# Attention with routed experts on one core: query and key evictions by halves, value products two units at a visit, and an earlier negation of the row maxima

## The chip, the core and the metric

One NeuronCore of a Trainium2 chip runs the whole kernel. The metric is the device time of one execution in microseconds (us). The engines are TensorE (PE, with its weight loads shown apart as PEld), VectorE (DVE), ScalarE (ACT), GpSimd (POOL) and SyncE (SP), which issues most transfers. PE writes its results to PSUM, which has eight banks of 128x512 float32.

## What is computed

From x (4 batches of 1024 tokens, 128 channels) the reference computes, cut to what matters:

```python
xn = layernorm(x)
q, k, v = (heads(xn @ W + b) for W, b in ((Wq, bq), (Wk, bk), (Wv, bv)))  # 16 heads of 8
attn = q @ k.T / sqrt(8) + alibi            # causal, softmax over keys
a = (softmax(attn) @ v) @ Wo + bo
top2 of 8 experts by xn @ Wr, weights by softmax of the two logits
f = sum over the two: weight * (silu(xn @ Wg) * (xn @ Wu)) @ Wd / sqrt(12)
return x + a + f
```

Everything is float32. Queries and keys are split into three bfloat16 parts so that the products of the scores can be formed from bfloat16 operands.

## The kernel before, in words

**First stage (to about 64 us).** For each batch b, DVE normalises eight tiles of tokens (`normalise`, L1003). PE transposes them (`transpose_tokens`, L1317, banks 0 and 1, two halves of 512 tokens). ACT copies them out (`copy_tokens`, L794). PE then forms queries (`project(b, 0, i)`, L1340, banks 2 and 6 for b of 1 and more), the router's logits (`route`, L1326, bank 0), keys (`project(b, 1, i)`, banks 0 and 1) and values (`value`, L1349, banks 2 and 6 again), i being the half. ACT evicts queries and keys in `take_later(b, s)` (L810 to L824; s = 0 queries, 1 keys): it waits for both halves, then writes both as float32 (`full`), then both as bfloat16 (`split`), 4 instructions of 128x512. Values wait for the queries' eviction, since they take the same banks, and the next batch's transposes wait for the keys' eviction. `copy_logits` (L798) empties bank 0 of the logits, for which the keys' projection waits. POOL splits what was evicted (`split_later`, L665 to L674), and SP stores the parts to memory and loads them back by groups. In batch 1, ACT also computes standard deviations (L789) and loads the table of the exponential (L868) between the copy of the logits and the eviction.

PE's order of this stage is the generator `later_pieces` (L1370): 6 pieces of batch 1 ahead, and then one piece after every second chunk of group 0 (L1470 to L1475): chunk 0, values (1, 0), chunks 1 and 2, transposes (2, 0), chunks 3 and 4, values (1, 1), chunks 5 and 6, transposes (2, 1), chunks 7 and 8, queries (2, 0) with logits, and so on to batch 3.

**Main stage (about 64 to 491 us).** There are 16 groups g, each four heads of one batch. The scores of a group are formed twice: once with queries on the partitions, for the row maxima (a *chunk*, L1400, 38 of them; DVE takes each one's maximum, L1159 with the causal bias or L1164 without), and once with keys on the partitions, with the negated maxima as three more rows of `qs` (a *score*, L1429, 38 of them; ACT takes the exponential, L888). Chunks of group g + 1 are formed beside the scores of group g. In step i of group g, PE issues chunk i of group g + 1, score i + 3 of group g, and then those value products (`products(g, u)`, L1447, bank 6, four heads side by side in strips of 32 columns) that `PRODUCTS_AT` (L129) puts at i. A group has 12 units u; units 0 to 3 are 512, 384, 256 and 128 columns wide, 4 to 7 are 512, 8 to 11 again 512 to 128. Units 4 to 7 of the chunks (11 to 26) are plain 512 wide reductions.

What sets the order around the change:
- Chunks take four banks in turn (`TURN_BANKS`, L58). A transposition of the maxima (L1411) takes a turn of its own, after chunk 1 (half 1 of the group) and after chunk 18 (half 0 of the next one). So chunk 14 waits for the read of chunk 10, chunk 19 for that of chunk 16, chunk 21 for that of chunk 18, chunk 23 for that of 19 and chunk 31 for that of 27.
- Scores take three banks in turn (`SCORE_BANKS`), so score j waits for the exponential j - 3.
- The exponentials of unit u wait for the products of unit u - 4 (four buffers `prob`, L886), products of unit 4 wait for the copy `take_out(g, 0)` (L879), which ACT does after exponential 18.
- POOL zeroes the upper triangle of the first 128 columns of a diagonal unit (L744) once its exponentials are done. The products of that unit wait for it.
- The maxima's way: ACT negates them (`negate_maxima`, L856; half 1 after exponential 4, half 0 of the next group after exponential 21), POOL splits them (`split_maxima`, L692 to L699; half 1 behind the triangle of unit 0, which waits for exponential 3), SP places them in `qs` (L513), and score 11 (unit 4) in step 8 waits for half 1.
- DVE has other work between the chunks: steps of the routing at `ROUTING_AT` in groups 0 to 5, and in groups 6, 10 and 14 the division of the attention by its sums (`divide`, L1185) in steps 14, 17, 20 and 23. In group 15 there are no chunks.

**Last stage (491 us to the end).** 71 tiles of routed tokens go through the experts (L1538, L1548), PE-bound. The change does not touch it.

Of the kernel before, what the change touches and what calls it, by code (L numbers as in the profile page):

```python
# [25 lines left out]
PARTS = 3  # L26
# [99 lines left out]

PRODUCTS_AT = (5, 7, 10, 14, 18, 23, 27, 31, 37, 37, 37, 40)  # L129
LATE_MAXIMA, EARLY_MAXIMA = 1, 18  # L130


# [89 lines left out]
def build(nc, x, Wq, bq, Wk, bk, Wv, bv, Wo, bo, Wr, Wg, Wu, Wd, out):  # L222
# [10 lines left out]
    with ctx:  # L233
# [3 lines left out]
        def sem(name):  # L237
            return ctx.enter_context(nc.semaphore(name))

        def sems(name, n=2):  # L240
            return [sem(f"{name}{i}") for i in range(n)]
# [14 lines left out]
        full = [[weights[:, at:at + T] for at in (5 * T, 6 * T)], xb[0:2]]  # L256
# [4 lines left out]
        split = [a.bitcast(bf16).rearrange("p (s i t) -> p s i t", s=2, i=PARTS)  # L261
                 for a in (weights[:, 9 * T:12 * T], attn[:, T:4 * T])]
# [68 lines left out]
        s_rest, s_part2, s_part3 = [sems("s_" + n) for n in ("rest", "part2", "part3")]  # L331
        s_q_first, s_k_first = sems("s_q_first"), sems("s_k_first")
        s_split = [[None] + sems(f"s_split{i}_", B - 1) for i in range(2)]
        s_var, s_std, s_ln, s_xn, s_xt_ps, s_xt, s_qk_ps, s_qk, s_v_ps, s_v, s_lg_ps, s_lg = [
            sem("s_" + n) for n in ("var", "std", "ln", "xn", "xt_ps", "xt", "qk_ps", "qk", "v_ps", "v",
                                    "lg_ps", "lg")]
# [37 lines left out]
        STORED = ((2 * PARTS - 1) * 16, PARTS * 16)  # L374
# [25 lines left out]
        def banks_of(b, what):  # L400

            wide, narrow = ((0, 1), (2, 3), (4, 5), (6, 7)), ((0, 1), (2, 6), (0, 1), (2, 6))
            return (wide if b == 0 else narrow)[what]
# [374 lines left out]
        def _(act):  # L778
# [7 lines left out]
            def deviations(k, lo, hi):  # L786

                act.wait_ge(s_var, k + 1)
                nc.scalar.activation(stat[2][:, lo * BT:hi * BT], stat[1][:, lo * BT:hi * BT], ACT.Sqrt).then_inc(s_std, 1)  # L789

            def copy_tokens(b):
                for i in range(2):
                    act.wait_ge(s_xt_ps, 2 * b + i + 1)
                    nc.scalar.copy(xt[b % 2][:, i * HALF:(i + 1) * HALF], ps[:, i, :]).then_inc(s_xt, 1)  # L794

            def copy_logits(b):
                act.wait_ge(s_lg_ps, b + 1)
                nc.scalar.copy(logits[:, b * BT * E:(b + 1) * BT * E], ps[:, 0, 0:BT * E]).then_inc(s_lg, 1)  # L798
# [10 lines left out]

            def take_later(b, s):  # L810

                act.wait_ge(s_qk_ps, 4 * b + 2 * s + 2)
                if b >= 2:
                    act.wait_ge(s_rest[s], b)
                if b == 2:
                    for hf in range(2):
                        act.wait_ge((s_q_first, s_k_first)[s][hf], (5, PARTS)[s] * 16)
                if b == 3:
                    act.wait_ge(s_split[s][1], STORED[s])
                for dst in (full[b % 2][s], split[b % 2][:, s, 0, :]):  # L820
                    for i, bank in enumerate(banks_of(b, 1 + s)):
                        last = nc.scalar.activation(dst[:, i * HALF:(i + 1) * HALF], ps[:, bank, :], ACT.Identity,
                                                    bias=affine[s][0], scale=affine[s][1])
                    last.then_inc(s_qk, 1)  # L824

            def take_values(b):
                dst = vall[:, b * T:(b + 1) * T].rearrange("p (g j c) -> p j g c", g=NHG, j=BT)
                for i, bank in enumerate(banks_of(b, 3)):
                    act.wait_ge(s_v_ps, 2 * b + i + 1)
                    nc.scalar.copy(dst[:, 4 * i:4 * i + 4], ps[:, bank, :].rearrange("p (j g c) -> p j g c", j=4, g=NHG)  # L830
                                   ).then_inc(s_v, 1)
# [19 lines left out]
            def negate_maxima(g, hf):  # L851

                act.wait_ge(s_chunk, filled("maxima", g, hf))
                if g:
                    act.wait_ge(s_mt, 2 * g + hf - 1)
                nc.scalar.mul(negated[hf][:, :], ps[0:HG * QT, bank_of("maxima", g, hf), 0:P], -1.0  # L856
                              ).then_inc(s_negated, 1)

            for b in range(1, B):
                if b > 1:  # L860
                    take_values(b - 1)
                if b == 3:
                    negate_maxima(0, 0)
                copy_tokens(b)
                copy_logits(b)
                if b == 1:
                    deviations(2, 2, B)
                    nc.scalar.activation(warm[:, 1:2], warm[:, 0:1], ACT.Exp).then_inc(s_warm, 1)  # L868
                for s in range(2):
                    take_later(b, s)  # L870
            take_values(B - 1)


# [7 lines left out]
            def exponentials(g, j):  # L881

                u, h, heads = SCORES[j]
                n = HALF - prob_unit(u)[2]
                if h == 0 and (g or u >= PROBS):
                    act.wait_ge(s_pv, g * UNITS + u - PROBS + 1)  # L886
                act.wait_ge(s_score, g * FILLS + j + 1)
                nc.scalar.activation(prob[u % PROBS][:, h:h + heads, 0:n],  # L888
                                     ps[:, score_bank(g, j), 0:heads * n].rearrange("p (c t) -> p c t", c=heads),
                                     ACT.Exp).then_inc(s_exp, 1)  # L890

            for g in range(G):
                for j in range(FILLS):
                    exponentials(g, j)
                    if (g, j) == (COUNT_GROUP, COUNT_AT):
                        act.wait_ge(s_gap, 1)
                        nc.scalar.activation(rs[:, 4, :], rs[:, 3, :], ACT.Exp).then_inc(s_gap_exp, 1)
                    if j == 4:
                        negate_maxima(g, 1)
                    if j == 5 and g:  # L900
                        take_out(g - 1, 1)
                    if j == 18:
                        take_out(g, 0)
                    if j == 21 and g + 1 < G:
                        negate_maxima(g + 1, 0)
# [26 lines left out]
            for n in range(NT // QT):  # L932
                act.wait_ge(s_fin, n + 1)
                b, hf = divmod(n, 2)
# [369 lines left out]
        def _(pe):  # L1304
# [186 lines left out]
            for g in range(G):  # L1491
                ahead = g + 1 < G
                for i in range(FILLS):
# [13 lines left out]
                    for u in range(UNITS):  # L1507
                        if PRODUCTS_AT[u] == i + FILLS and g:
                            products(g - 1, u)
                        if PRODUCTS_AT[u] == i:  # L1510
                            products(g, u)
# [3 lines left out]
            for u in range(UNITS):  # L1515
                if PRODUCTS_AT[u] >= FILLS:
                    products(G - 1, u)
# [68 lines left out]
```

## Time and profile before

| what | us |
|---|---|
| three runs | 710.8, 709.75, 708.32; median 709.75 |
| the profiled execution, its own time | 708.52 |
| its span, first to last instruction | 706.8 |
| PE, DVE, ACT, POOL busy | 669.9 (95%), 567.5 (80%), 421.9 (60%), 307.4 (43%) |
| mean granted TensorE clock | 0.981 |
| the chain that ended last | PE 79%, DVE 7%, DMA 4%, issue 3%, ACT 3%, POOL 3% |

The profiled execution took 1.7 us more than its span. Busy times of matmuls overlap each other, and their ends are modelled, so for PE the distance from one start to the next says more than the duration. A line of the timeline gives start, duration, engine, line, operation, tiles, number of instructions merged into it, and in brackets how long the engine sat idle before it and who ended that.

### The profile page before, as it was taken

What the parts mean: (1) busy time and instruction counts of PE and PEld (TensorE: products, weight loads), DVE (VectorE), ACT (ScalarE), POOL (GpSimd) and SP (SyncE); (2) the same over time, 40 slices, a digit from 0 to 9 for tenths busy, and PEclk for the clock granted to TensorE, in tenths of its full rate; (3) what the DMA queues carried; (4) which work ended last, traced back from release to release, by engine and by line L of the source; (5) the groups of instructions that cost most, each with busy time, mean ns of one, the idle gap of its engine ahead of it and who ended that gap; (6) DMA issues with size and microseconds to landing.
All of it is one profiled execution on the core that took longest, in us unless ns stands there. A gap on an engine that the chain in (4) does not pass through costs nothing.

```text
span 706.8 us, 17621 instructions
## 1 busy us (share of the span) xinstructions
PE 669.9 (95%) x5588; PEld 416.0 (59%) x5589; DVE 567.5 (80%) x1785; ACT 421.9 (60%) x877; POOL 307.4 (43%) x446
## 2 busy tenths in 40 slices
PE   8789999999999999999999999999999999999970
PEld 6565344344344344344344344346999999999960
DVE  7888999999998999999999999963766666666636
ACT  4546777777777777777777777786333333333320
POOL 2262563563233565565565564531333333333330
PEclk9899999999999999999999999999999999999995
DMA  9651663563644433455443345222522222222219
GB/s 209 184 160 48 141 142 87 185 138 89 199 114 119 130 119 104 128 154 138 124 121 100 115 118 133 91 96 48 116 47 48 54 46 49 50 51 49 48 39 349
DMA packets 115108, 79.14 MB, mean 112 GB/s; under 512 B 59696, under 2 KB 99120, under 8 KB 114912
## 3 DMA queue, kind: packets, MB, share of 16 engines
q1 hardware_dynamic: 108368, 65.00, 36.4%
q0 software_dynamic: 4608, 9.71, 4.2%
q10 hardware_dynamic: 2064, 3.58, 1.7%
q8 instruction: 36, 0.59, 0.4%
q14 instruction: 32, 0.26, 0.1%
HBM read 45.00 MB, written 32.84 MB: 110 GB/s over the span
## 4 chain that ended last, share of the span: by engine, by line
PE 79%; DVE 7%; DMA 4%; issue 3%; ACT 3%; POOL 3%; SPq 1%; POOLq 0%; DVEq 0%; ACTq 0%
PE ps L1538 18%; PE ps L1447 17%; PE ps L1400 17%; PE ps L1429 14%; PE ps L1548 9%; DVE junk L1159 2%; DMA qs<-mt 2%; DMA xn_all<-routed 2%; POOL prob_sb L744 1%; ACT prob_sb L888 1%; PE ps L1340 1%; PE ps L1461 1%; DVE mx L1164 1%; PE ps L1349 1%; DVE prob_sb L965 1%
## 5 line engine op out<-in xcount | busy, mean ns | idle before, releaser
L888 ACT ACTIVATE prob_sb<-ps 128x512 f32<-128x512 f32 (+1 forms) x608 | 306.2, 577 | 106.4 <-PE ps L1429 80.3
L1159 DVE CUSTOM_DVE_ANT_0 junk<-ps,causal_sb 128x256 bf16<-128x256 f32 (+3 forms) x512 | 219.9, 484 | 27.8 <-PE ps L1400 24.6
L1429 PE MATMUL ps<-qs,ks 103*128 103x128 bf16 (+4 forms) x1152 | 224.3, 273 | 2.3 <-DMA qs<-mt 1.4
L1400 PE MATMUL ps<-ks,qs 75*128 75x512 bf16 (+3 forms) x768 | 223.9, 329 | 1.3 <-ACT row_x L856 0.6
L1164 DVE TENSOR_REDUCE mx<-ps 128x1 f32<-128x512 f32 x256 | 158.6, 680 | 5.3 <-PE ps L1400 4.8
L1447 PE MATMUL ps<-prob_sb,vs 128*32 128x512 f32 (+3 forms) x1536 | 156.8, 496 | 0.1
L744 POOL TENSOR_SCALAR_AFFINE_SELECT prob_sb<-prob_sb 128x512 f32<-128x512 f32 x128 | 80.1, 638 | 174.7 <-ACT prob_sb L888 174.7
L1400 PEld LDWEIGHTS ps<-ks,qs 75*128 75x128 bf16 x768 | 70.3, 98 | 123.7 <-DVE mx L1164 44.5
L1429 PEld LDWEIGHTS ps<-qs,ks 78*128 78x128 bf16 (+1 forms) x1152 | 101.0, 98 | 64.3 <-ACT prob_sb L888 9.6
L1538 PE MATMUL ps<-row_out_all,qs 128*128 128x128 f32 x1136 | 138.4, 275 | 0.0
L1538 PEld LDWEIGHTS ps<-row_out_all,qs 128*128 128x128 f32 x1136 | 132.5, 192 | 0.2 <-issue 0.2
L771 POOL DMA_INDIRECT routed<-row_out_all,y_idx x71 | 68.7, 967 | 126.7 <-DVE y_idx L1278 103.5
L1267 DVE TENSOR_TENSOR prob_sb<-ps,prob_sb 128x512 f32<-128x512 f32 x71 | 49.1, 692 | 64.7 <-ACT prob_sb L913 46.8
L919 ACT ACTIVATE row_out_all<-ps,row_meta 128x128 f32<-128x128 f32 x71 | 26.1, 367 | 88.2 <-PE ps L1548 88.2
L1548 PE MATMUL ps<-weights,prob_sb 128*128 x568 | 75.1, 275 | 0.0
L724 POOL DMA_INDIRECT slots<-xn_all,slot_of x64 | 63.5, 993 | 16.0 <-issue 15.5
L1548 PEld LDWEIGHTS ps<-weights,prob_sb 128*128 128x128 f32 x568 | 69.1, 192 | 0.2 <-issue 0.2
L1447 PEld LDWEIGHTS ps<-prob_sb,vs 128*32 128x32 f32 x1536 | 33.6, 108 | 51.6 <-issue 28.3
L913 ACT ACTIVATE prob_sb<-ps 128x512 f32<-128x512 f32 x71 | 42.4, 597 | 35.7 <-PE ps L1538 35.7
L1197 DVE COPY qs<-weights 128x1024 f32 x71 | 49.1, 693 | 6.1 <-issue 1.9
L1206 DVE STREAM_TRANSPOSE row_out_all<-row_x 128x128 f32<-128x128 f32 x71 | 21.3, 301 | 0.0
L1159 DVE DVE_READ_ACCUMULATOR2_ANT mx<- 128x1 f32 x256 | 21.0, 82 | 0.0
(147 smaller groups left out, 389.8 us busy)
## 6 DMA issues: line engine op xcount, KB each, us to landing
qs<-q_split SPq DMA_DIRECT2D x96, 96.0 KB
ks<-k_split SPq DMA_DIRECT2D x96, 96.0 KB
results<-ot SPq DMA_DIRECT2D x32, 256.0 KB, 2.4
slots<-padrow SPq DMA_DIRECT2D x9, 520.0 KB, 7.8
row_x<-slots SPq DMA_DIRECT2D x144, 32.0 KB
q_split<-attn SPq DMA_DIRECT2D x10, 256.0 KB, 3.1
weights<-in_L_ffn_Wg SPq DMA_DIRECT2D x8, 256.0 KB, 3.0
weights<-in_L_ffn_Wu SPq DMA_DIRECT2D x8, 256.0 KB, 3.5
```

The source lines that it names most:

```text
L724: pool.indirect_dma_start(slots[:, :], bass.IndirectOffsetOnAxis(ap=slot_of[:, n, r:r + 1], axis=0), xn[:, n, :], None).then_inc(s_scatter ...
L744: nc.gpsimd.affine_select(out=first, in_=first, compare_op=ALU.is_ge, fill=0.0, base=0, pattern=[[0, HG], [1, P]], channel_multiplier=-1). ...
L771: pool.indirect_dma_start(routed[:, :], bass.IndirectOffsetOnAxis(ap=y_idx[s % 4][:, :], axis=0), y_out[s % 2][:, :], None).then_inc(s_rou ...
L888: nc.scalar.activation(prob[u % PROBS][:, h:h + heads, 0:n], ps[:, score_bank(g, j), 0:heads * n].rearrange("p (c t) -> p c t", c=heads), ...
L1159: ins = nc.vector.tensor_tensor_reduce(out=junk[bank][:, k * n:(k + 1) * n], in0=src, in1=causal_sb[:, HALF - n:HALF], scale=1.0, scalar=N ...
L1164: ins = nc.vector.tensor_reduce(dst[:, at:at + 1], src, AX.X, ALU.max)
L1197: nc.vector.tensor_copy(wgu[s % 2][:, :].rearrange("p (w x) -> p w x", w=2), both[:, :, bass.ds(e * HID, HID)]).then_inc(s_wgu, 1)
L1400: last = nc.tensor.matmul(ps[:, bank_of("chunk", g, i), k * n:(k + 1) * n], qs[g % 2][0:ROW_MAX, qt // QT, h + k, (qt % QT) * P:(qt % QT + ...
L1429: last = nc.tensor.matmul(ps[:, score_bank(g, j), k * n + lo - q0:k * n + hi - q0], ks[g % 2][0:rows, kt // QT, h + k, (kt % QT) * P:(kt % ...
L1447: last = nc.tensor.matmul(ps[32 * h:32 * h + 32, 6, q0:HALF], vs[g % 2][:, kt, h, :], prob[u % PROBS][:, h, 0:HALF - q0],  start=(kt == 0) ...
L1538: last = nc.tensor.matmul(ps[:, 2 * w + s % 2, j * P:(j + 1) * P], wgu[s % 2][:, at:at + P], row_t[s % 2][:, :], start=True, stop=True)
L1548: last = nc.tensor.matmul(ps[:, 6 + s % 2, 0:C], hid[s % 2][:, j * P:(j + 1) * P], wd_sb[:, bass.ds(e * HID + j * C, C)], start=(j == 0), ...
```

## The change

`take_later` evicts by halves: it waits for one half, writes its float32 and its bfloat16 form, and then goes to the next; the number of signals stays the same. The copy of the logits moves from ahead of the eviction to behind its first half. In batch 1 the queries' eviction moves ahead of the standard deviations and the table load. The products of units 2, 4 and 6 move to the steps of units 3, 5 and 7 (step 10 to 14, 18 to 23, 27 to 31). The negation of half 1 moves from behind exponential 4 to behind exponential 2.

```diff
-PRODUCTS_AT = (5, 7, 10, 14, 18, 23, 27, 31, 37, 37, 37, 40)
+PRODUCTS_AT = (5, 7, 14, 14, 23, 23, 31, 31, 37, 37, 37, 40)
...
             def take_later(b, s):
 
-                act.wait_ge(s_qk_ps, 4 * b + 2 * s + 2)
-                if b >= 2:
-                    act.wait_ge(s_rest[s], b)
-                if b == 2:
-                    for hf in range(2):
-                        act.wait_ge((s_q_first, s_k_first)[s][hf], (5, PARTS)[s] * 16)
-                if b == 3:
-                    act.wait_ge(s_split[s][1], STORED[s])
-                for dst in (full[b % 2][s], split[b % 2][:, s, 0, :]):
-                    for i, bank in enumerate(banks_of(b, 1 + s)):
+                for i, bank in enumerate(banks_of(b, 1 + s)):
+                    act.wait_ge(s_qk_ps, 4 * b + 2 * s + 1 + i)
+                    if i == 0:
+                        if b >= 2:
+                            act.wait_ge(s_rest[s], b)
+                        if b == 2:
+                            for hf in range(2):
+                                act.wait_ge((s_q_first, s_k_first)[s][hf], (5, PARTS)[s] * 16)
+                        if b == 3:
+                            act.wait_ge(s_split[s][1], STORED[s])
+                    for dst in (full[b % 2][s], split[b % 2][:, s, 0, :]):
                         last = nc.scalar.activation(dst[:, i * HALF:(i + 1) * HALF], ps[:, bank, :], ACT.Identity,
                                                     bias=affine[s][0], scale=affine[s][1])
                     last.then_inc(s_qk, 1)
+                    if s == 0 and i == 0:
+                        copy_logits(b)
...
                 copy_tokens(b)
-                copy_logits(b)
+                take_later(b, 0)
                 if b == 1:
                     deviations(2, 2, B)
                     nc.scalar.activation(warm[:, 1:2], warm[:, 0:1], ACT.Exp).then_inc(s_warm, 1)
-                for s in range(2):
-                    take_later(b, s)
+                take_later(b, 1)
             take_values(B - 1)
...
-                    if j == 4:
+                    if j == 2:
                         negate_maxima(g, 1)
```

## Rows read from the trace of the kernel before

**Rows 1.** Busy time by stretch: start:end, length, engines, granted clock, DMA share, GB/s.

```profile
285.00:301.00 16.00, 16.00 (x113) 6.19 (x112) 15.07 (x42) 12.56 (x26) 9.72 (x15) 1.00 0.51 143
232.00:248.00 16.00, 15.84 (x108) 5.82 (x108) 15.58 (x41) 12.62 (x26) 9.21 (x13) 1.00 0.45 136
```

**Rows 2.** Timeline of the first stage, 25 to 50 us.

```profile
26.78 0.21 ACT L798 COPY logits<-ps 128x64 f32<-128x64 f32 x1 [3.76 <-PE ps L1326]
...
29.80 1.25 ACT L822 ACTIVATE weights<-ps,bias_q_scaled 128x512 f32<-128x512 f32 x2
...
32.25 2.08 PE L1349 MATMUL ps<-wv_sb,attn 128*128 128x128 f32 x8 [3.00 <-ACT attn L822]
...
34.97 1.06 PE L1317 MATMUL ps<-ident,xn_all 128*128 128x128 f32 x4
...
39.97 1.12 PE L1340 MATMUL ps<-weights,wq_sb 128*128 128x512 f32 x2 [0.51 <-ACT weights L794]
...
41.22 2.12 POOL L670 TENSOR_TENSOR weights<-weights,attn 128x1024 f32<-128x1024 f32 x1 [13.82 <-DVE xn_all L1003]
...
49.38 0.63 PE L1317 MATMUL ps<-ident,xn_all 128*128 128x128 f32 x4 [0.84 <-ACT weights L822]
```

**Rows 3.** Busy time by stretch, as rows 1, where PE's clock fell and before it rose.

```profile
31.00:32.00 1.00, 0.00 (x0) 0.00 (x0) 1.00 (x4) 1.00 (x3) 0.00 (x0) 0.59 0.04 5
...
37.00:38.00 1.00, 1.00 (x6) 1.00 (x6) 0.68 (x4) 0.00 (x0) 0.00 (x0) 0.50 0.60 191
```

**Rows 4.** Timeline of PE in group 8: visits of unit 3 and of unit 5.

```profile
288.70 0.43 PE L1447 MATMUL ps<-prob_sb,vs 128*32 128x128 f32 x8
289.06 0.39 PE L1400 MATMUL ps<-ks,qs 75*128 75x512 bf16 x1
...
293.77 0.38 PE L1400 MATMUL ps<-ks,qs 75*128 75x512 bf16 x1
293.99 0.38 PE L1429 MATMUL ps<-qs,ks 78*128 78x512 bf16 x1
294.30 1.07 PE L1447 MATMUL ps<-prob_sb,vs 128*32 128x512 f32 x8
295.30 0.39 PE L1400 MATMUL ps<-ks,qs 75*128 75x512 bf16 x1
```

**Rows 5.** Timeline of PE in group 5: the visit of units 8 to 10.

```profile
223.32 2.14 PE L1447 MATMUL ps<-prob_sb,vs 128*32 128x512 f32 x24
...
225.40 0.39 PE L1400 MATMUL ps<-ks,qs 75*128 75x512 bf16 x1
```

**Rows 6.** Timeline of group 8: DVE's reads of chunks 11 to 23.

```profile
287.51 8.01 DVE L1164 TENSOR_REDUCE mx<-ps 128x1 f32<-128x512 f32 x13
```

**Rows 7.** Timeline of group 6: reads of chunks 18 to 20 on DVE.

```profile
239.53 1.87 DVE L1164 TENSOR_REDUCE mx<-ps 128x1 f32<-128x512 f32 x3
```

**Rows 8.** Timeline of PE in group 6: chunk 21.

```profile
240.26 0.39 PE L1400 MATMUL ps<-ks,qs 75*128 75x512 bf16 x1
```

**Rows 9.** Timeline of group 8, steps 1 to 8: the way of the maxima.

```profile
280.01 0.27 PE L1411 MATMUL ps<-ident,mx_all 128*16 128x128 f32 x1
...
280.49 0.63 POOL L744 TENSOR_SCALAR_AFFINE_SELECT prob_sb<-prob_sb 128x512 f32<-128x512 f32 x1 [0.59 <-ACT prob_sb L888]
...
280.69 0.25 ACT L856 ACTIVATE row_x<-ps 16x128 f32<-16x128 f32 x1
...
281.08 0.28 POOL L692 CAST mt<-row_x 16x128 bf16<-16x128 f32 x1
...
282.29 0.42 POOL L699 TENSOR_TENSOR mt<-row_x,mt 16x128 bf16<-16x128 f32 x1
...
285.08 0.38 PE L1429 MATMUL ps<-qs,ks 78*128 78x512 bf16 x1
```

**Rows 10.** DMA issues of the page: the last number is us from issue to landing.

```profile
qs<-mt SPq DMA_DIRECT2D x96, 4.0 KB, 1.7
```

**Rows 11.** Who waited for whom: us in total, times, longest.

```profile
PEld ps L1429 <- DMA qs<-mt: 3.2, 5, 0.9
```

## The prediction

> **What bounds the kernel now.** The chain of waits is PE for 79% of the span, so I looked first at how tightly PE is packed in a group, then at what runs just behind it. From score 11 to chunk 32 of an ordinary group PE never pauses, but DVE is busy 15.07 of 16 us; in a group with the division DVE is busy 15.58 of 16 [rows 1]. So the main stage has two engines near their limit, four PSUM banks apart. In the first stage the timeline shows the opposite: engines wait for one another. ACT sits 3.76 us idle and then copies the logits; the queries of batch 1 are evicted only from 29.80 on, behind the standard deviations and the table load; PE waits 3.00 us for them until 32.25 [rows 2].
>
> **Part 1, evictions by halves (first stage).** The queries of batch 1 fit into ACT's idle 3.76 us: half 0 (two instructions, 1.25 us) ahead of the logits at 26.78, half 1 behind them, done near 28.1, when the standard deviations come due anyway. The keys then start at 29.80 in the queries' place and end at 32.2, where the queries ended. The values (1, 0) go from 32.25 to about 29.2, and the transposes (2, 0), which wait for the keys, from 34.97 to 32.25: 2.7 us [rows 2].
>
> More follows from the clock. After 2 us of idle it was 0.59 and then 0.50 until 38 [rows 3], so values, chunks and transposes ran at 1.2 GHz. Now the longest idle stretch is from about 30.6 to 32.25, 1.65 us. If the clock stays at 2.4 GHz, transposes (0.45), chunks 3 and 4 (0.45), values (0.9), chunks 5 and 6, transposes (0.8), and ACT's copies (0.9) put the queries (2, 0) at 35.8 and not at 39.97 [rows 2]: 4.2 us. If it falls all the same, the gain is 2.9. I take 4.0, as the idle is shorter than the one that cost the clock. Behind it, DVE's normalisation of batch 3, and with it POOL's splitting at 41.22, move up by 4.0 too, so they don't take the stall's place. Then the wait of 0.84 for the keys of batch 2 at 49.38 goes [rows 2], as only two of the four instructions now follow the second half. The later logits cost nothing: PE reaches the keys' projection two chunks later. Sum: **-4.8** (ends -5.5 and -3.0).
>
> **Part 2, products two units at a visit.** A visit costs 0.36 for 128 columns (288.70 to 289.06) and 1.00 for 512 (294.30 to 295.30) [rows 4], so 0.213 per 128 columns and 0.147 besides; three units of nine such pieces should take 2.07 and take 2.08 [rows 5]. Before a visit stands 0.31 from the score's start, where 0.22 lies between a chunk and its score [rows 4]: 0.09 more. A merged visit saves 0.235, three of them in each of 16 groups 11.3 us, if PE alone were the limit. The Trainium skill says as much (TensorEngine Tiling (Array Packing), Key Properties): a change of the tiling mode drains the engine. The trace agrees with a price per visit, and by that rule alone this part would give -11.
>
> But DVE reads a 512 chunk every 0.60 us (thirteen in 8.01) [rows 6], and PE without visits makes one every 0.44. Before, a visit of 1.0 stood after each four or five steps and DVE kept level. Now steps 15 to 23 have none. Chunk 21 waits for the read of chunk 18, which ends at 287.51 + 7 x 0.60 + 0.68 = 292.4 [rows 6] whatever PE does, as DVE has been reading without a pause; that this wait binds when PE is early is shown in group 6, where the read ends at 239.53 + 0.67 = 240.20 and chunk 21 starts at 240.26 [rows 7, 8]. From 292.45, two steps (0.88), the score and the opening (0.53) and 0.147 + 8 x 0.213 = 1.85 for units 4 and 5 put chunk 24 at 295.71, 0.41 later than 295.30 [rows 4]. During the long visit DVE runs dry by some 0.8. Steps 24 to 31 give 0.23 back. An ordinary group loses **0.18**.
> - Groups 0 to 4 have routing work on DVE. The same sum gives +0.49 at chunk 24 and, since chunk 31 then waits for the read of 27, +0.33 at chunk 32.
> - Groups 6, 10, 14: DVE has nothing spare [rows 1]. Chunk 31 comes when it came before, and the visit behind it is 0.85 longer: +0.83.
> - Group 15 has no chunks; ACT and PE about share it: 0.
>
> Sum: 7 x 0.18 + 5 x 0.33 + 3 x 0.83 = **+5.4** (ends -11.3, if DVE never bound, and +8, if each of 15 groups lost half a us).
>
> **Part 3, earlier negation.** It should bring the maxima sooner to score 11. In rows 9 the split (281.08) starts when POOL's triangle ends, 280.49 + 0.63, and not with the negation, over by 280.94 [rows 9]. So nothing is gained. And ACT now waits, between exponentials 2 and 3, for the transposition that PE starts at 280.01 and that is readable by about 280.33 (estimate: its 0.27 and a little). Exponential 3 ran from 279.82 (it takes 0.60 and ended at 280.42, just before the triangle); now it starts near 280.5, **0.68 later**, and triangle, split, placement and landing move with it [rows 9]. Queued behind it on ACT are exponentials 4 and 5, for whose banks scores 7 and 8 wait; they are just in time.
> In an ordinary group the last part lands at 282.71 + 0.1 + 1.7 = 284.5, against 285.08 for score 11 [rows 9, 10]: 0.1 to 0.2 of the shift shows, and DVE, the nearer limit there, hides it: 0.03. PE's loader waits for this landing five times now, 3.2 us in all [rows 11]; I find nothing to spare in groups 0, 2, 6, 10, 14 and 15. There the shift counts: 3 x 0.66 in 6, 10, 14; in group 2, with one more ACT instruction ahead, 0.55 of 0.9; 0.35 in group 15; group 0 is hidden by DVE. Sum: 2.0 + 0.55 + 0.35 + 0.3 = **+3.2** (ends -0.5 and +6, each group's full shift for half of them).
>
> **The sum.** -4.8 + 5.4 + 3.2 = +3.8 us. The profiled execution took 708.52, so 712.3 by its scale; the median of the runs is 1.2 above it, so I give 713.5. About 2 us (0.3%) is what a measurement can tell from no change.
>
> **Rivals.**
> - *DVE catches up in time* (0.15). For: DVE idles 5% in an ordinary group, and the steps after 31 are light for it. Against: the delay falls on PE, which has no slack to return. If ordinary groups broke even and the landings hid half, 1.5 + 0.5 remain as costs: 707. This ends on the other side; it decides at chunk 24, if that comes by 295.3.
> - *PE is the only limit* (0.07). The visits' 11.3 are saved in full: -4.8 - 11.3 + 3.2, 697. The chunk 21 of group 6 speaks against it.
> - *The parts cancel* (0.13): within 2 us of 709.75.
> - *The first stage gives back its gain* (0.10): the clock falls at 31 and the stores hold up the splitting; -1.5 + 8.6, 717.
> - *As forecast* (0.55), the negation doing nothing that it is for.
>
> A second rule bears on this. The Trainium skill (Perfetto Trace Analysis, Optimization Strategy) reads the same gap repeating on an engine that should be full as a sign of too few PSUM buffers. Here PE has almost no such gap yet; by my sum the change makes one, at chunks 19 to 22.
>
> Faster by over 0.3%: 0.22; within: 0.13; slower: 0.65. The range, 707.0 to 717.5, takes in the forecast, the catch-up, the cancelling and most of the loss of the first gain.
>
> **What would show it.** After: values (1, 0) at 29 to 30, queries (2, 0) at 35.8 with a clock of 1.00 between 32 and 38, the first exponential 4 to 5 us earlier. In an ordinary group: PE loader waits on DVE before chunks 19 to 22, DVE idle about 0.8 before chunk 24, score 11 to chunk 32 not shorter. ACT idle about 0.6 before each negation of half 1, the triangle of unit 0 0.7 later, and more waits on the landing of `qs<-mt`. I am wrong if an ordinary group is shorter than now from its first chunk to the next group's, or if the triangle does not move.

## The result, and the profile after

| kernel | median us | runs | ratio to before |
|---|---|---|---|
| before, same comparison | 710.27 | 708.32 to 711.59, 4 runs | |
| changed | 725.1 | 717.77 to 733.19, 4 runs | 1.0177 [1.0095, 1.0258] |
| before, second comparison | 709.04 | 706.52 to 714.28, 17 runs | |
| changed, second comparison | 722.8 | 716.81 to 726.79, 6 runs | 1.0176 [1.0142, 1.0209] |

The change costs 12.5 us (0.0176 x 709), three times the +3.8 of the forecast, and its executions lie much further apart than those of before. The ratios leave out the execution of 733.19 us as a slow one, over 1.5% above the fastest of its kernel. That one is the first profiled (span 731.4); from its page, the line of busy times and the line of the granted clock in 40 slices (tenths, 9 is full), and behind them the same two lines of the second profiled execution (726.79 us, span 725.0):

```profile
PE 684.4 (94%) x5588; PEld 420.3 (57%) x5589; DVE 567.0 (78%) x1785; ACT 418.7 (57%) x877; POOL 309.0 (42%) x446
...
PEclk9799999999999899999899999989999999999995
...
PE 678.2 (94%) x5588; PEld 416.4 (57%) x5589; DVE 567.1 (78%) x1785; ACT 418.7 (58%) x877; POOL 309.0 (43%) x446
...
PEclk9999999999999899999899999899999999999995
```

PE is busy for 14.5 us longer than before in the first, 8.3 in the second, with the same matmuls. The lines of the clock say why. In the first a slice is 18.3 us; the clock is down in the second slice, and in the 14th, 20th and 27th, which begin at 238, 347 and 475 us, in groups 6, 10 and 14. The second execution has the same three falls and none in the first stage. The clock by stretches, in the first execution, columns as in [rows 1]:

```profile
24.00:26.00 2.00, 1.09 (x8) 0.86 (x8) 1.93 (x5) 0.91 (x2) 0.00 (x0) 0.95 0.50 163
26.00:28.00 2.00, 1.78 (x2) 0.84 (x3) 1.93 (x5) 0.16 (x1) 0.00 (x0) 0.50 0.49 141
28.00:32.00 4.00, 4.00 (x15) 2.88 (x13) 3.16 (x15) 1.26 (x2) 2.31 (x4) 0.50 0.90 258
32.00:36.00 4.00, 3.70 (x9) 2.28 (x10) 0.99 (x6) 2.73 (x5) 0.00 (x0) 0.50 0.44 139
...
245.00:246.00 1.00, 0.49 (x2) 0.20 (x3) 1.00 (x3) 1.00 (x3) 0.85 (x1) 1.00 0.20 67
246.00:248.00 2.00, 1.48 (x6) 0.38 (x5) 2.00 (x5) 1.46 (x4) 1.45 (x4) 0.92 0.10 33
248.00:250.00 2.00, 2.00 (x5) 0.46 (x3) 2.00 (x5) 1.19 (x2) 0.35 (x1) 0.50 0.04 6
250.00:252.00 2.00, 2.00 (x13) 0.60 (x16) 1.51 (x3) 0.60 (x1) 0.00 (x0) 0.50 0.59 207
252.00:254.00 2.00, 2.00 (x9) 0.13 (x2) 0.00 (x0) 0.00 (x0) 0.00 (x0) 0.50 0.72 211
```

The first four rows answer to [rows 3]: in this execution the clock fell at about 26 us, before the stretch where the change has its gain. The others answer to the second of [rows 1]: in group 6 the clock fell near 248 and stayed at 0.50 (1.2 of 2.4 GHz) for some 7 us. Ahead of the fall PE was busy for 0.49 us of one and 1.48 of two. Two lines of DVE and three of PE in the same group show what it stood for:

```profile
246.23 0.61 DVE L1187 TENSOR_TENSOR attn<-attn,padrow 128x256 f32<-128x256 f32 x1
246.77 1.87 DVE L1166 TENSOR_REDUCE mx<-ps 128x1 f32<-128x512 f32 x3
```
```profile
247.50 0.48 PE L1402 MATMUL ps<-ks,qs 75*128 75x512 bf16 x1 [0.52 <-DVE mx L1166]
...
250.04 3.64 PE L1449 MATMUL ps<-prob_sb,vs 128*32 128x512 f32 x16
```

DVE reads three chunks, multiplies 0.61 us for the division, reads three. PE waits 0.52 for the read of a bank, forms two steps, then visits units 4 and 5 for 3.64 us at 1.2 GHz, where at 2.4 GHz the same visit takes 1.93. DVE has nothing to read meanwhile.

An ordinary group loses far less. PE in group 8 (answers to [rows 4]) and DVE (answers to [rows 6]):

```profile
300.12 0.86 PE L1449 MATMUL ps<-prob_sb,vs 128*32 128x256 f32 x16
300.91 0.39 PE L1402 MATMUL ps<-ks,qs 75*128 75x512 bf16 x1
...
303.18 0.39 PE L1402 MATMUL ps<-ks,qs 75*128 75x512 bf16 x1 [0.23 <-DVE mx L1166]
...
304.37 0.39 PE L1402 MATMUL ps<-ks,qs 75*128 75x512 bf16 x1
...
305.78 1.93 PE L1449 MATMUL ps<-prob_sb,vs 128*32 128x512 f32 x16
307.64 0.39 PE L1402 MATMUL ps<-ks,qs 75*128 75x512 bf16 x1
```
```profile
299.45 7.86 DVE L1166 TENSOR_REDUCE mx<-ps 128x1 f32<-128x512 f32 x13
308.07 1.89 DVE L1166 TENSOR_REDUCE mx<-ps 128x1 f32<-128x512 f32 x3 [0.76 <-PE ps L1402]
```

Between the visit of units 2 and 3 (300.12) and that of 4 and 5 (305.78) the chunks first follow each other as PE can, and from 303.18 each 0.60 us as DVE reads; then DVE stands idle 0.76 us during the long visit. That is the mechanism of the forecast. The way of the maxima in group 8 (answers to [rows 9]):

```profile
291.71 0.27 PE L1413 MATMUL ps<-ident,mx_all 128*16 128x128 f32 x1
...
292.02 0.27 ACT L859 ACTIVATE row_x<-ps 16x128 f32<-16x128 f32 x1 [0.52 <-PE ps L1413]
...
292.84 0.63 POOL L744 TENSOR_SCALAR_AFFINE_SELECT prob_sb<-prob_sb 128x512 f32<-128x512 f32 x1 [1.24 <-ACT prob_sb L890]
...
293.41 0.56 ACT L881 COPY ot<-ps 128x512 f32<-128x512 f32 x1
293.42 0.28 POOL L692 CAST mt<-row_x 16x128 bf16<-16x128 f32 x1
...
294.12 0.64 PE L1449 MATMUL ps<-prob_sb,vs 128*32 128x512 f32 x4 [0.15 <-ACT ot L881]
```

ACT stands 0.52 us ahead of the negation (292.02), and the triangle (292.84) follows step 0's chunk by 1.97 us, where it was 1.32 before: 0.65 later. The last row is new: PE's products of unit 0 wait 0.15 us for the copy `take_out` of the former group (L881, start 293.41), which stands behind exponential 5.

Where the time went, by starts of chunks in the profiled executions (a group lasts from its first chunk to the next group's, group 14 to the first exponential of group 15):

| stretch, us | before | halves alone | pairs alone | negation alone | changed, again |
|---|---|---|---|---|---|
| first chunk at | 28.87 | 34.96 | 29.09 | 35.56 | 30.30 |
| first score at | 64.03 | 63.84 | 64.67 | 65.98 | 60.00 |
| groups 0 to 4 | 134.32 | 134.70 | 136.53 | 136.08 | 138.36 |
| 5, 7, 8, 9, 11, 12, 13 | 184.73 | 184.74 | 186.99 | 186.60 | 188.63 |
| 6, 10, 14 | 81.20 | 81.42 | 86.63 | 83.02 | 94.48 |
| group 15 | 26.39 | 26.38 | 26.71 | 26.71 | 27.05 |
| the rest | 215.46 | 215.55 | 215.49 | 214.94 | 215.81 |
| span | 706.8 | 707.3 | 717.7 | 714.0 | 725.0 |

The last column minus the first: -4.0, +4.0, +3.9, +13.3, +0.7, +0.4 and nothing else: 18.2. So three groups of sixteen hold most of the loss of this execution. Two readings need care. This execution is the slowest of its six (726.79, median 722.8), so its falls weigh more in the table than in the median. And the first chunk came at 34.4 to 37.1 us in 6 of the 14 profiled executions of this study and at 28.8 to 30.3 in the other 8, with and without the change, so medians over several executions mix both.

### The profile page after: what moved, and what is told of

It is laid out like the page before. It is cut to its first block, busy times and chain, and to the rows that moved or that the text cites. A ratio compares the mean times of both kernels' runs of the same rounds, so it can differ in the third digit from the quotient of the medians.

```text
span 731.4 us, 17621 instructions
## 1 busy us (share of the span) xinstructions
PE 684.4 (94%) x5588; PEld 420.3 (57%) x5589; DVE 567.0 (78%) x1785; ACT 418.7 (57%) x877; POOL 309.0 (42%) x446
## 4 chain that ended last, share of the span: by engine, by line
PE 66%; DVE 17%; DMA 5%; ACT 4%; issue 4%; POOL 3%; SPq 1%; POOLq 0%; ACTq 0%; DVEq 0%
PE ps L1540 17%; PE ps L1449 14%; PE ps L1402 11%; PE ps L1431 9%; PE ps L1550 9%; DVE mx L1166 8%; DVE junk L1161 5%; ACT prob_sb L890 3%; PE ps L1342 2%; DMA qs<-mt 2%; DMA xn_all<-routed 2%; DMA weights<-in_L_attn_x 2%; POOL prob_sb L744 1%; PE ps L1463 1%; PE ps L1351 1%
## 5 line engine op out<-in xcount | busy, mean ns | idle before, releaser
L890 ACT ACTIVATE prob_sb<-ps 128x512 f32<-128x512 f32 (+1 forms) x608 | 301.1, 580 | 124.7 <-PE ps L1431 100.4
L1402 PE MATMUL ps<-ks,qs 75*128 75x512 bf16 (+3 forms) x768 | 226.4, 332 | 7.3 <-DVE mx L1166 4.9
L1431 PE MATMUL ps<-qs,ks 103*128 103x128 bf16 (+4 forms) x1152 | 227.7, 276 | 4.9 <-DMA qs<-mt 3.7
L1449 PE MATMUL ps<-prob_sb,vs 128*32 128x512 f32 (+3 forms) x1536 | 152.0, 507 | 2.2 <-ACT ot L881 1.2
L1431 PEld LDWEIGHTS ps<-qs,ks 78*128 78x128 bf16 (+1 forms) x1152 | 96.4, 98 | 74.7 <-ACT prob_sb L890 23.5
L1449 PEld LDWEIGHTS ps<-prob_sb,vs 128*32 128x32 f32 x1536 | 39.6, 110 | 68.0 <-issue 38.2
L1161 DVE DVE_READ_ACCUMULATOR2_ANT mx_late<- 128x1 f32 x256 | 21.0, 82 | 0.0
```

The costliest lines, as they stand in the source:

```text
L890: nc.scalar.activation(prob[u % PROBS][:, h:h + heads, 0:n], ps[:, score_bank(g, j), 0:heads * n].rearrange("p (c t) -> p c t", c=heads), ...
L1161: ins = nc.vector.tensor_tensor_reduce(out=junk[bank][:, k * n:(k + 1) * n], in0=src, in1=causal_sb[:, HALF - n:HALF], scale=1.0, scalar=N ...
L1402: last = nc.tensor.matmul(ps[:, bank_of("chunk", g, i), k * n:(k + 1) * n], qs[g % 2][0:ROW_MAX, qt // QT, h + k, (qt % QT) * P:(qt % QT + ...
L1431: last = nc.tensor.matmul(ps[:, score_bank(g, j), k * n + lo - q0:k * n + hi - q0], ks[g % 2][0:rows, kt // QT, h + k, (kt % QT) * P:(kt % ...
L1449: last = nc.tensor.matmul(ps[32 * h:32 * h + 32, 6, q0:HALF], vs[g % 2][:, kt, h, :], prob[u % PROBS][:, h, 0:HALF - q0],  start=(kt == 0) ...
```

## The experiments

All against the kernel before on the same chip, times over before by ratio times its median (709.04 for the first four, 709.0 for the next, 709.48 for the last).

### The three parts, each alone

Halves alone: the diff of `take_later` and the order of its calls, nothing else.

> Only the evictions by halves (with the logits' copy behind the first half); products and negation as before. The theory: this part does what the forecast said, -4.8 us, since the 0.84 and the 3.00 us that PE waited go, and PE's clock stays at its higher level while it does. From the changed kernel's trace, in which batch loads landed 3 us late, the stretch from the first chunk to the first score shrank from 35.16 to 28.88 us, so up to -6. Rival: halves themselves bring the later first chunk (37.09 against 28.87), and this alone is slower by 2 us or more.

Measured: 705.47 us, ratio 0.9950 [0.9926, 0.9974], -3.5.

Pairs alone:

```diff
-PRODUCTS_AT = (5, 7, 10, 14, 18, 23, 27, 31, 37, 37, 37, 40)
+PRODUCTS_AT = (5, 7, 14, 14, 23, 23, 31, 31, 37, 37, 37, 40)
```

> Only PRODUCTS_AT changed. The theory: this carries the loss. 12 groups lose about 0.4 each (5 us), and in groups 6, 10 and 14 PE waits for DVE's division long enough that the granted clock falls to 0.50 for the paired visit: about 4 us each, 12 in all; together +15 to +19. Rival (the forecast's own sum): +5.4, with the falls of the clock due to the negation or to the shifted first stage.

Measured: 721.39 us, 1.0181 [1.0145, 1.0217], +12.8.

Negation alone:

```diff
-                    if j == 4:
+                    if j == 2:
                         negate_maxima(g, 1)
```

> Only the negation of half 1 moved from exponential 4 to 2. The theory: +1 to +3.2: the triangle of unit 0 starts 0.68 later in every group, ordinary groups hide it behind DVE, groups 2, 6, 10, 14 and 15 show it. Rival: nothing, within 1 us, as DVE hides it everywhere; second rival: it brings the clock's fall in groups 6, 10, 14 and costs over 8.

Measured: 715.22 us, 1.0075 [1.0056, 1.0093], +5.3.

The changed kernel again, in the same comparison:

> The changed kernel once more, for the spread of its runs (717.8 to 733.2 so far) and a second trace. If the falls of the clock in groups 6, 10 and 14 belong to the change, they are in this trace too, whatever the first stage did; if they are chance, some of the three groups last 28 to 29 us instead of 32.

Measured: 722.8 us, +12.5 [10.1, 14.8]. The parts add up to 14.6, so they hardly act on each other in the median. Within pairs alone the trace has both outcomes side by side, group 6 (240 to 246) and group 14 (456 to 462):

```profile
240.00:242.00 2.00, 1.39 (x7) 0.23 (x5) 2.00 (x5) 1.90 (x5) 1.58 (x2) 1.00 0.20 67
242.00:244.00 2.00, 1.47 (x7) 0.51 (x7) 2.00 (x4) 1.43 (x3) 1.76 (x5) 1.00 0.11 35
244.00:246.00 2.00, 2.00 (x19) 0.52 (x17) 2.00 (x5) 1.34 (x3) 0.00 (x0) 1.00 0.13 44
...
456.00:458.00 2.00, 1.53 (x7) 0.48 (x5) 2.00 (x4) 2.00 (x5) 0.97 (x1) 1.00 0.19 67
458.00:460.00 2.00, 1.33 (x5) 0.34 (x6) 2.00 (x5) 1.79 (x5) 1.14 (x3) 0.99 0.00 0
460.00:462.00 2.00, 2.00 (x6) 0.59 (x4) 2.00 (x4) 0.89 (x3) 0.64 (x2) 0.50 0.02 4
```

PE's busy time ahead is much the same, 1.39 and 1.47 of 2 us there, 1.53 and 1.33 here. In group 6 the clock held and the group took 27.81 us; in group 14 it fell and the group took 30.52 (before: 27.49 and 26.31). With the negation on top it fell in all three groups, in both profiled executions of the changed kernel.

These groups hold two costs that can be told apart. From chunk 15 to chunk 24 they took 6.73 us before; in pairs alone 7.79 and 7.80 where the clock held (groups 6 and 10) and 10.73 where it fell (group 14). So the waits for DVE cost 1.06 a group, and a fall costs another 2.9. Chunks 7 to 14 of these groups take anything from 5.4 to 6.6 us, and differ without merges too (5.80 to 6.26 within the run with halves and the negation behind exponential 3), so some tenths between whole groups tell nothing.

How often the clock fell in executions without a profile is not shown, but the mean granted clock of each is on record. The profiled execution of 726.79 us has 0.972, which makes 2 x (1 - 0.972) x 725 = 41 us at 0.50: three falls of nearly 7 us and the last 20 us of the span, where PE has no work and every execution profiled here is at 0.50. The one of 716.81 has 0.983, so 24 us (an estimate, as the clock is given to three digits), of which again 20 belong to the end: at most one fall, worth 2.9, and it is still 7.8 us slower than before. So the waits alone cost more than the forecast, and the number of falls sets most of the distance from 717 to 727.

### Is it the clock, and what brings it down

Single visits again in groups 6, 10 and 14 of the changed kernel:

```diff
-                        if PRODUCTS_AT[u] == i:
+                        if (SINGLE_AT if g in (6, 10, 14) else PRODUCTS_AT)[u] == i:
```

> The changed kernel, but in groups 6, 10 and 14 alone (those in which VectorE divides the values) the value products keep the steps that they had before. Theory (the granted clock falls there because the merged visits leave TensorE idle ahead of them): these groups took 31.8 to 32.0 us from first piece to first piece in the changed kernel, 27.4 before, and the sooner negation adds some 0.4, so they take 27.8 to 28.2 with the clock at full speed throughout, and the whole is 3 x 3.9 = 11.7 us shorter than the changed kernel, about 711 beside 709 for the kernel before. Rival (something else of the change, the sooner negation or the stage ahead, brings the clock down): the clock still falls in these groups and the time stays near 723.

Measured: 714.92 us, 1.0090 [1.0062, 1.0119], +6.4. The groups took 27.87, 27.68 and 27.13 us, as expected, with no fall in them. The whole came out 4 us above the expected 711: that number took the price of three falls off a median in which not every execution has three. (The profiled execution, 720.8, is the slowest here: its clock fell early, with the first chunk at 36.40, and once more in group 15, where it was 0.67 on average from 484 to 488 us.) The merged visits in three groups cost 6 us in the median (+12.5 less +6.4), and 12 where the clock fell in all three (94.48 less 82.68).

Merged visits everywhere, but PE given work where it waited:

```diff
-                for k in range(heads):
+                for k in [*range(heads)] * (2 if g in (7, 11, 15) and 17 <= i <= 22 else 1):
```

> The changed kernel with its merged visits everywhere, but at steps 17 to 22 of groups 6, 10 and 14 every piece of the first pass is multiplied twice into its bank (the same numbers), so that TensorE works where it waited for VectorE; about 6 x 0.25 = 1.5 us more matmuls in each of three groups. Theory (the fall of the clock is TensorE's own idleness, and VectorE's division alone costs about 1 us a group): the clock stays up, pieces 19 to 24 take 5.0 to 5.5 us and not 7.9, groups 6, 10 and 14 take 28.5 to 29.3 us each and not 31.8, and the whole is 7 to 10 us shorter than the changed kernel, 713 to 716. Rival (the wait for VectorE is the cost and the clock only goes with it): nothing is gained, 722 to 727, as the doubled pieces can only add.

Measured: 719.36 us, 1.0145 [1.0121, 1.0169], +10.3, so 2.2 less than the changed kernel's 12.5, and the two intervals overlap. The trace is clearer. Group 6 of this run, busy time by stretch:

```profile
241.00:242.00 1.00, 0.76 (x5) 0.20 (x3) 1.00 (x3) 1.00 (x3) 0.88 (x1) 1.00 0.20 67
242.00:243.00 1.00, 1.00 (x6) 0.36 (x5) 1.00 (x3) 0.63 (x3) 0.56 (x1) 1.00 0.20 67
243.00:244.00 1.00, 0.74 (x4) 0.21 (x3) 1.00 (x2) 0.89 (x2) 0.81 (x3) 1.00 0.00 0
244.00:245.00 1.00, 1.00 (x7) 0.45 (x5) 1.00 (x3) 0.58 (x2) 0.42 (x1) 1.00 0.02 4
```

The same chunks, the same DVE, the same long visit, 18 matmuls more in three groups, and the clock is 1.00 throughout the main stage: the groups took 29.26, 28.63 and 27.80 us, where the changed kernel took 31.80, 31.85 and 30.83. More work on PE made them 2.5 to 3.2 us shorter. From chunk 15 to 24 each took 8.23 us: 6.73 with single visits, 1.06 for DVE's pace, and 0.44 that the doubled chunks cost; with the fall the changed kernel takes 10.78 to 10.85. This is one profiled execution, and pairs alone kept the clock in two of three groups without any help; but the mean clocks of the others go the same way: 0.976 to 0.986 in these five, 0.970 to 0.983 in the nine of the changed kernel that the ratios count. The median gained less than the 7 to 10 expected since that price, too, was read from an execution with three falls; where the clock hardly falls there is nothing to gain (fastest 717.06 here, 716.81 of the changed kernel).

The division moved out of the stretch without visits:

```diff
-DIVIDED_AT = (14, 17, 20, 23)
+DIVIDED_AT = (7, 24, 29, 33)
```

> The changed kernel as it is, merged visits and all, but VectorE's four multiplications of groups 6, 10 and 14 stand at steps 7, 24, 29 and 33 instead of 14, 17, 20 and 23: stretches in which VectorE was idle for 0.2 to 0.5 of a microsecond in the kernel before. Theory (the clock fell because TensorE waited for a VectorE that had 0.62 us of division more in the stretch of the merged visit of units 4 and 5): no fall of the clock in these groups, 27.0 to 27.9 us each as in an ordinary group of the changed kernel (26.8) plus what of the division does not fit, and the whole near 714, where the run with single visits in these groups came out 5.9 above the kernel before. Rival (the merged visit alone brings the clock down wherever a group has anything more to do): a fall remains and the time stays over 719.

Measured: 718.25 us, 1.0116 [1.0062, 1.017], +8.2, 713.66 to 722.33. The profiled execution (span 713.2, against 725.0 for the changed kernel, both with an early first chunk) has groups 6, 10 and 14 at 27.81, 27.95 and 27.28 us and no fall in any. By the trace the theory holds. The median lies 4 above the expected 714, between two groups of executions: 713.66, 714.26 and 714.99, with mean clocks of 0.984 to 0.987, are where the theory has them, and 721.51, 721.84 and 722.33, with 0.974 to 0.977, are where the rival has them. No profile shows where the clock fell in the latter. The profiled execution also shows a fall that I had not looked for, in group 15, where there are no chunks:

```profile
476.00:480.00 4.00, 3.38 (x24) 1.03 (x23) 3.38 (x3) 3.54 (x7) 0.27 (x1) 0.88 0.11 40
480.00:484.00 4.00, 4.00 (x22) 3.24 (x21) 3.15 (x5) 3.09 (x7) 0.00 (x0) 0.70 0.31 81
```

Group 15 took 28.16 us there and 27.05 in the changed kernel, so a fall also came outside these three groups, and cost 1.1 us.

### Which merge costs

```diff
-PRODUCTS_AT = (5, 7, 10, 14, 18, 23, 27, 31, 37, 37, 37, 40)
+PRODUCTS_AT = (5, 7, 14, 14, 18, 23, 31, 31, 37, 37, 37, 40)
```

> The kernel before with the products of units 2 and 3 at step 14 and of units 6 and 7 at step 31, but units 4 and 5 at 18 and 23 as before. Theory (by the pieces' times in the run with all pairs, only the pair 4 and 5 costs: pieces 15 to 24 take 6.72 us instead of 6.24 in an ordinary group and 7.8 to 10.7 instead of 6.73 in groups 6, 10 and 14; pieces 8 to 15 take 0.08 less and 24 to 32 0.13 less in ordinary groups, more in groups 0 to 4): summed over the groups -0.7 us, 707.5 to 709.5 beside 709 for the kernel before. Rival (each merge costs its share of what all three cost, 12.8 us): two thirds of that, 716 to 718.

Measured: 710.56 us, 1.0024 [1.0010, 1.0038], +1.7: between theory and rival, much nearer the theory. Ordinary groups took 26.09 us for 26.28, so these two merges do save there, 0.19 a group. What I had wrong is groups 6, 10 and 14: 84.07 us in sum for 81.20. With units 6 and 7 merged the steps to chunk 31 wait for DVE, which has the division to catch up with: chunks 24 to 31 took 6.37 to 6.39 us for 5.50 to 5.52, near the 0.83 that the forecast had for these groups, and chunks 15 to 23 took 0.23 longer.

### The negation's cost

The negation as in the change, and `take_out` one exponential sooner:

```diff
-                    if j == 4:
+                    if j == 2:
                         negate_maxima(g, 1)
-                    if j == 5 and g:
+                    if j == 4 and g:
                         take_out(g - 1, 1)
```

> The kernel before with the negation of the maxima ahead of exponential 3 (as in the change) and the copy of the former group's second half of values, for which the products of unit 0 wait, one exponential sooner as well, behind exponential 4. Theory (0.23 us a group of the negation's cost was that copy, pushed later by the negation): steps 3 to 6 go back from 2.45 to about 2.22 us, and of the 5.3 us that the sooner negation alone cost some 2 are left, 710 to 712. Rival 1 (the negation costs by the time that it takes from ScalarE, wherever the copy stands): 714 to 716 as with the negation alone. Rival 2: the copy now waits itself for the last products of the former group, and ScalarE stands for it ahead of exponential 5: 715 or more.

Measured: 715.92 us, 1.0097 [1.0078, 1.0115], +6.9: my theory of this run fell. Group 8:

```profile
285.25 0.56 ACT L879 COPY ot<-ps 128x512 f32<-128x512 f32 x1
...
285.71 1.69 ACT L888 ACTIVATE prob_sb<-ps 128x384 f32<-128x384 f32 x4
...
286.24 0.40 PE L1429 MATMUL ps<-qs,ks 103*128 103x128 bf16 x4 [0.32 <-ACT prob_sb L888]
...
286.57 1.07 PE L1447 MATMUL ps<-prob_sb,vs 128*32 128x512 f32 x8
```

Now exponential 5 stands behind the copy (285.25, 0.56 long), starts at 285.71, and score 8 (286.24) waits 0.32 us for it, as it needs its bank. Chunks 3 to 6 took 2.71 us; 2.45 with the negation alone, 2.22 before. So the copy is not at the wrong place. ACT has lost time in front of exponential 3, and whatever stands last among exponentials 3 to 5 and the copy passes it on to PE. ACT's wait ahead of the negation is there in the run with the negation alone (us, times), and not before:

```profile
  PE ps L1411: 7.6, 14
```

That leaves ACT's wait as the cause, which the next run tests from the other side.

Evictions by halves, and the negation behind exponential 3:

```diff
-                    if j == 4:
+                    if j == 3:
                         negate_maxima(g, 1)
```

> Evictions by halves alone, and the second negation of every group one exponential sooner, behind exponential 3, not two as in the change. Theory (what the sooner negation cost was ScalarE's wait for the transposed maxima, 0.52 us ahead of exponential 3, which the products of unit 0 and score 8 get through the later exponentials; behind exponential 3 the transposed maxima are just there): no cost, the time of the halves alone, 705 to 706, perhaps 0 to 1 less. Rival (a negation ahead of any of the exponentials 3 to 5 costs what the change's did, 5.3 us, as it holds up the copy behind exponential 5): 708 to 711.

Measured: 705.18 us, 0.9934 [0.9901, 0.9966], -4.7, the time of the halves alone (705.47) within the intervals, with the groups' times those of before (ordinary 184.80 for 184.73, groups 6, 10 and 14 81.28 for 81.20, chunks 3 to 6 at 2.22). ACT's wait ahead of the negation is all but gone:

```profile
  PE ps L1413: 0.2, 1
```

Behind exponential 3 the negation is free; ahead of it, it costs 5.3 us. The maxima's transposition isn't readable sooner, and that decides.

### A kernel that beats both

Halves, and the division moved, the rest as before:

> Evictions of queries and keys by halves alone, with value products and negation as in the kernel before, and the division at steps 7, 24, 29 and 33. Theory (in the kernel before groups 6, 10 and 14 took 27.4 to 27.5 us where their neighbours took 26.3, and most of this is the division in the stretch in which VectorE had no idle time): three groups at 26.4 to 26.9, 1.5 to 3.3 us less than the 3.5 that the halves alone gave, 702 to 704. Rival (the rows for the division land too late for step 7, or the division costs its time wherever it stands): 705 to 708.

Measured: 703.38 us, 0.9919 [0.9883, 0.9955], -5.7. Groups 6, 10 and 14 took 79.78 us for 81.20, and where the second of [rows 1], from 6.6 us after the first chunk of group 6 on, had PE busy for 15.84 of 16 us and DVE for 15.58, the same stretch now has PE full:

```profile
227.00:243.00 16.00, 16.00 (x114) 6.27 (x113) 15.46 (x43) 12.57 (x26) 9.57 (x14) 1.00 0.45 134
```

The first stage of this execution, in which the first chunk came at 28.93, shows what part 1 of the change gives undisturbed. Clock by stretch, answering to [rows 3]:

```profile
28.00:30.00 2.00, 2.00 (x12) 1.32 (x11) 1.46 (x8) 1.97 (x5) 0.00 (x0) 1.00 0.90 272
30.00:32.00 2.00, 0.64 (x4) 0.14 (x3) 2.00 (x9) 2.00 (x4) 0.00 (x0) 1.00 0.39 118
32.00:34.00 2.00, 1.59 (x13) 1.49 (x14) 2.00 (x7) 0.75 (x2) 0.00 (x0) 1.00 0.51 157
34.00:36.00 2.00, 1.50 (x13) 1.04 (x12) 2.00 (x10) 1.56 (x3) 0.00 (x0) 1.00 0.44 118
36.00:38.00 2.00, 2.00 (x13) 1.50 (x14) 2.00 (x8) 0.87 (x2) 0.65 (x1) 1.00 0.74 217
```

and PE (answers to [rows 2]):

```profile
29.15 1.05 PE L1351 MATMUL ps<-wv_sb,attn 128*128 128x128 f32 x8
...
32.41 0.63 PE L1319 MATMUL ps<-ident,xn_all 128*128 128x128 f32 x4 [1.77 <-ACT attn L823]
...
35.97 1.12 PE L1342 MATMUL ps<-weights,wq_sb 128*128 128x512 f32 x2 [0.50 <-ACT weights L794]
```

Values (1, 0) at 29.15 for 32.25, transposes (2, 0) at 32.41 for 34.97, queries (2, 0) at 35.97 for 39.97. The first score came at 58.64 for 64.03, 5.4 sooner. In the changed kernel's own profiled execution x landed late, which DVE shows:

```profile
11.31 1.65 DVE L967 BATCH_NORM_STATS2 prob_sb<-weights 128x6 f32<-128x128 f32 x8 [0.86 <-DMA weights<-in_L_attn_x]
```

PE idled behind that, its clock was 0.50 from 26 us on, the first chunk came at 37.09, and the first score at 65.97.

With two merges in groups 5, 7, 8, 9, 11, 12, 13 and 15:

> Evictions by halves, the division at steps 7, 24, 29 and 33, and in groups 5, 7, 8, 9, 11, 12, 13 and 15 the products of units 2 and 3 at step 14 and of units 6 and 7 at step 31, with units 4 and 5 alone as before; groups 0 to 4, 6, 10 and 14 keep single visits. Theory (ordinary groups of the run with two pairs took 26.09 us beside 26.28): 8 x 0.19 = 1.5 us less than halves with the moved division, 701 to 702.5. Rival (as in the run with two pairs, where nothing was left of it): no difference from that run.

Measured: 703.33 us, 0.9905 [0.9874, 0.9936], -6.7. Ordinary groups took 26.09 us as expected, but the median is that of the run before it and the ratio 1.0 us lower, with intervals that overlap: whether the 1.5 us are there can't be told. Both versions beat the kernel before and the changed one.

## Why the prediction was wrong

**The direction was right, the size was not**: slower by 12.5 where 3.8 was forecast, outside the range of 707.0 to 717.5.

- *Part 1, -4.8.* Right: 5.4 sooner to the first score with an early first chunk (its clock 1.00 from 28 to 38, as hoped), inside the ends. In the median it is -3.5: where the clock falls at 23 to 26 us already, halves gave 63.84 at the first score (before: 64.03). Of the twelve executions seven took 703.58 to 705.52 us, with mean clocks of 0.984 to 0.987, and five 708.28 to 709.71, with 0.978 or 0.979; the profiled one, in which the clock fell early, is of the latter. The forecast took one execution's early clock for granted. The Trainium skill (TensorE: Matmul & The Clock Gate, HAM oscillation — how this bites in real kernels) tells of a kernel whose clock goes down while PE waits for DMA. The rows agree in the main: ahead of the transposes of batch 1 PE waited 1.54 to 3.75 us, for a DVE that had itself waited for x to land, in the six executions in which the clock fell early, and 0.60 to 1.21 in seven of the other eight; in the eighth it waited 1.81 and the clock held.
- *Part 2, ordinary groups, 0.18 each.* Right in mechanism and nearly in size: 0.29 in six of the seven (0.54 in group 5, where DVE still has steps of the routing). Chunk 24 came 0.41 later in pairs alone, as forecast, DVE idled 0.76 (0.8), but steps 24 to 31 gave back 0.13 and not 0.23. Groups 0 to 4: 0.44 each, forecast 0.33. Together 4.5 instead of 2.9.
- *Part 2, groups 6, 10 and 14, 0.83 each.* **The step that failed.** "DVE has nothing spare" was followed into PE's waits, and these were priced as waits only. As waits they were a little dearer: chunk 31 was to come when it came before, with 0.83 behind it, but chunk 24 was 1.06 late already and nothing came back by chunk 32. (Whole groups, 27.81 and 28.30 for 27.49 and 27.40, hide this behind chunks 7 to 14, which happened to be shorter.) But PE, which now waits for DVE over several steps with no visit between, lost its clock in one of these groups in pairs alone (4.2 us longer than before) and in all three in the changed kernel (4.3 to 4.5 each): 13.3 us in that execution, where the forecast has 2.5, and 2.0 for the negation. In the median, where there are fewer falls, taking the merges out of these groups gave back 6.1. The forecast had the clock in its first stage and did not look at it here. The Trainium skill (TensorE: Matmul & The Clock Gate, A second HAM failure mode: psum-queue depth-cycling) describes short idle times between groups of matmuls, from cycling PSUM banks, after which the clock goes between its levels. The trace agrees: four banks, waits of 0.2 to 0.5 us, 1.00 to 0.50.
- *Part 3, +3.2.* Measured +5.3. The triangle is 0.65 later (forecast 0.68), and the negation brings nothing (right). By groups, the run with the negation alone shows +1.8 in 6, 10 and 14 (forecast 2.0) and +0.3 in group 15 (0.35), but +1.9 in the seven ordinary groups, where 0.2 was forecast, and +1.8 in groups 0 to 4 (0.6). The 2.0 was met by luck: 0.7 of the 1.8 is the 0.23 that nearly every group pays, and the rest, in chunks 7 to 14, where a later landing would show, was 1.1 in that execution and 0.3 in the one with the copy moved, so that no run bears out the 3 x 0.66. The step that failed is "they are just in time": behind exponentials 4 and 5 stands `take_out` of the former group, for which the products of unit 0 wait, and none of the three has time to spare. From chunk 3 to chunk 6 it takes 2.45 for 2.22 us in every group but 0 and 2, where it is 0.13 more.
- *The rivals.* None had the clock in the main stage; "the first stage gives back its gain" happened in some executions and explains the spread, not the loss. DVE did not catch up: in an ordinary group chunk 24, where that rival was to decide, came 0.41 later.
- *The price of a visit.* The Trainium skill's rule (TensorEngine Tiling (Array Packing), Key Properties), by which part 2 alone would give -11, has something in it where DVE keeps up: with two merges an ordinary group gains 0.19 us of the 0.47 that two saved visits should give.

What stays open: why the clock holds in one group and falls in its twin with PE as busy, and in which groups it fell in the executions of which only the mean clock is known.

## What to carry to other kernels

When a change takes work off the engine that bounds the kernel and leaves it waiting for the next one, price the clock too: find the stretch where the second engine is busiest, and ask what keeps TensorE busy there. A wait costs its own length; a fall of the clock cost 2.9 us more here, behind waits of 0.2 to 0.5. Before an instruction is moved ahead on an in-order queue, find when its input is readable: one place sooner was free, the second cost 5 us, and moving what stood behind it did not help.

## What the runs showed of the hardware

TensorE's granted clock fell in stretches in which the engine worked most of the time (busy for 1.33 of 2 us in one, for 1.48 in another), and stayed at 0.50 for some 7 us, so that a visit took 3.64 us for 1.93. Matmuls added there, which compute again what is there already, kept it at 1.00 and made the groups shorter. In one kernel, groups with the same instructions went both ways.
